# Four edits around the fourth norm: residual on VectorE, paired output products, rstd rows by transposes, gates ahead of the first scaled tile

**Profiler page.** One profiled execution on the slowest core, in us unless ns is written; L12 is line 12 of the kernel. 1 busy time (PEld: TensorE's weight loads), 2 busy tenths in 40 slices (PEclk: granted clock), 3 DMA queues, 4 the chain that ended last, 5 costly groups with the idle time before them and its releaser, 6 DMA issues.

```text
span 108.2 us, 1852 instructions; the slowest of 8 cores (103.9 to 108.2 us)
## 1 busy us (share of the span) xinstructions
PE 93.3 (86%) x500; PEld 74.4 (69%) x500; DVE 48.1 (44%) x117; ACT 32.3 (30%) x75; POOL 30.4 (28%) x45
## 2 busy tenths in 40 slices
PE   4509994966999999999979999899999998999940
PEld 1107862745777867888958878699998896767820
DVE  0000077783999972002581501476215718642262
ACT  2200065201362332137111542421446017732000
POOL 5005992090899900004160100024200200000040
PEclk9999999998599999999999999999999999999999
DMA  0999999999920000000000000000000000000002
GB/s 3 219 210 281 354 348 309 324 407 355 329 96 7 0 0 3 6 0 0 0 0 0 0 0 0 6 0 3 0 0 0 6 0 0 0 0 6 0 0 97
DMA packets 2128, 9.11 MB, mean 84 GB/s; under 512 B 253, under 2 KB 663, under 8 KB 1431
## 3 DMA queue, kind: packets, MB, share of 16 engines
q1 hardware_dynamic: 1911, 8.42, 23.8%
q10 hardware_dynamic: 208, 0.58, 2.5%
HBM read 8.74 MB, written 0.26 MB: 83 GB/s over the span
## 4 chain that ended last, share of the span: by engine, by line
PE 71%; DVE 7%; DMA 7%; issue 6%; ACT 3%; POOL 2%; POOLq 1%; DVEq 1%; ACTq 0%
PE D L912 12%; PE U L901 10%; DMA x<-d_x 7%; PE M L834 5%; PE M L1112 5%; PE T L1112 4%; PE M L901 4%; PE D L1032 4%; PE M L957 3%; PE M L1010 3%; PE T L821 3%; POOL stack L410 2%; PE T L1032 2%; PE U L1032 2%; PE M L965 2%
## 5 line engine op out<-in xcount | busy, mean ns | idle before, releaser
L398 POOL TENSOR_TENSOR rstd<-mv,mhalf 128x2 f32<-128x2 f32 (+1 forms) x9 | 6.3, 706 | 54.0 <-DVE mv L647 54.0
L912 PE MATMUL D<-dn_w,r 128*128 128x256 f32 x64 | 16.5, 385 | 0.3 <-ACT r L524 0.3
L901 PE MATMUL U<-x1T,up_w 128*128 128x256 f32 x44 | 13.2, 433 | 0.7 <-DVE x1T L597 0.7
L912 PEld LDWEIGHTS D<-dn_w,r 128*128 128x128 f32 x64 | 11.7, 190 | 2.3 <-issue 0.8
L901 PEld LDWEIGHTS U<-x1T,up_w 128*128 128x128 f32 x44 | 9.0, 214 | 2.6 <-issue 0.9
L834 PE MATMUL M<-x 128*128 128x256 f32 x16 | 5.9, 548 | 4.1 <-DMA x<-d_x 4.1
L623 DVE SCALAR_TENSOR_TENSOR stage<-stage 128x512 f32<-128x512 int32 x8 | 9.2, 1160 | 0.0
L834 PEld LDWEIGHTS M<-x 128*128 128x128 f32 x16 | 4.5, 290 | 6.0 <-issue 5.0
L524 ACT ACTIVATE r<-U,cols 128x256 f32<-128x256 f32 x11 | 5.2, 473 | 11.2 <-PE U L901 11.1
L602 DVE TENSOR_REDUCE nmx<-M 128x1 f32<-128x256 f32 x2 | 0.8, 424 | 12.5 <-PE M L834 12.5
L410 POOL TENSOR_TENSOR stack<-late,stack 48x512 fp32r<-48x512 f32 (+2 forms) x5 | 6.3, 1259 | 0.3
(11 more groups left out here) (184 smaller groups left out, 175.6 us busy)
## 6 DMA issues: line engine op xcount, KB each, us to landing
stage<-d_q SPq DMA_DIRECT2D x3, 1024.0 KB, 14.4
mup<-d_moe_up SPq DMA_DIRECT2D x1, 1280.0 KB, 20.9
mdn<-d_moe_dn SPq DMA_DIRECT2D x1, 1280.0 KB, 24.7
stage<-d_q SPq DMA_DIRECT2D x2, 512.0 KB, 10.3
l<-d_l SPq DMA_DIRECT2D x1, 520.0 KB, 19.0
x<-d_x SPq DMA_DIRECT2D x2, 256.0 KB, 7.3
late<-d_lora ACTq DMA_DIRECT2D x1, 480.0 KB, 6.9
rows<-d_rows SPq DMA_DIRECT2D x1, 256.0 KB, 18.2
```

Source lines behind the costliest of these rows:

```text
L398: g.tensor_tensor(rstd[n][:, at], mv[n][:, at, 1], mhalf[:, 0:at.stop - at.start], ALU.pow).then_inc(ln_r[n], 1)
L901: op = mm(u_bank(n), up_w[:, t, k * P:(k + 1) * P], x1T[:, t, half(h)], start=t == 0, stop=t == DT - 1, skip_group_check=True)
L912: return mm(presum(2, 2 * h + c), rbuf[n % RING][:, tok(c)], dn_w[:, k, :], start=k == 0 and (c == 0 or h == 1), stop=k == HT - 1, skip_gr ...
```

**Timings so far.**

- median of 3 runs: 110.34 us
- the profiled execution: its own time, span of its slowest core: 109.76 us, 108.2 us
- granted TensorE clock, mean of core 1 (the slowest): 0.984
- TensorE matmul, VectorE, ScalarE, GpSimd busy: 86%, 44%, 30%, 28%
- scan's last part (line 726): 81.99 to 83.00 us
- residual products of the fourth norm (line 883): 80.96 to 82.07 us
- state products of the first two hidden groups (line 1045): 1.08 us of the chain
- one hidden group, x2n by expert weights (line 1032): 0.89 to 1.01 us of the chain
- row of the fourth norm's rstd on TensorE (line 1055): from 88.27 us
- last expert products on TensorE end: 103.95 us

**Computes.**

```python
x = _layernorm(x + _L0_attn_ref(x))          # norm 1
x = _layernorm(x + _L0_ffn_ref(x, ...))      # norm 2, gives x2n
x = _layernorm(x + _L1_attn_ref(x, ...))     # gives x3
x = _layernorm(x + _L1_ffn_ref(x, ...))      # output

# _L1_attn_ref: x_norm is the norm of a gated shift of x ("third norm" of the kernel)
k, v = x_norm @ W_key.T, x_norm @ W_value.T  # 64 wide
wkv = exp(-u * sigmoid(k)) * v
state = state * w + wkv                      # scan over 512 tokens
output = states @ W_output.T                 # 64 -> 256

# _L1_ffn_ref: 8 experts of width 128, top 2, and a shared one of width 256
logits = xf @ gate_w;  gates = softmax of the top 2
h = gelu(xf @ w1[e] + b1[e]);  routed = sum_e gates[e] * (h @ w2[e] + b2[e])
shared = gelu(xf @ shared_w1 + shared_b1) @ shared_w2 + shared_b2
```

**Modification.** Four edits. (1) The identity products `resid.4` go; VectorE adds x2n to the output product and writes the sum to SBUF, and the statistics and ScalarE's scaling read it there. (2) The two output products, which both had their 64 rows in the lower partitions and shared a bank, now lie on different halves of the partitions (the second reads the copy of the states that ScalarE had already been making, and a second copy of the centred weight) and write different banks. (3) The rows of rstd (`rbc.0`, `rbc.1`, `rbc4`) are made by transposes in place of products with the identity. (4) In the orders, `logitsS` and two state products stand before the output products, `rbc4` and four state products before the last two hidden groups, and VectorE's `gates` and `gates_write` before `hmul.0`.

```diff
 pe:
-    ... h.0.4 rbc.1 h.1.0 logits resid.4.0 resid.4.1 h.1.1
-    outp.0 outp.1 logitsS hS.0.2.1.3 h.1.2 h.1.3 h.1.4 rbc4 hS.4.6.5.7 hS.8.9 gT resid.5.0 resid.5.1 gbc.0 ...
+    ... h.0.4 rbc.1 h.1.0 logits h.1.1
+    logitsS hS.0.2 outp.0 outp.1 hS.1.3 h.1.2 rbc4 hS.4.6.5.7 h.1.3 h.1.4 hS.8.9 gT resid.0 resid.1 gbc.0 ...
 dve:
-    ln_sum.4.0 ln_sum.4.1 ln_aggr.4.0 ln_aggr.4.1 gating gate_scale hmul.0 gates gates_write hmul.1 hmul.2 egate.0 ...
+    residual.0 residual.1 ln_sum.4.0 ln_sum.4.1 ln_aggr.4.0 ln_aggr.4.1 gating gate_scale gates gates_write hmul.0 hmul.1 hmul.2 egate.0 ...

-        wo_all, wo_mean, woc = sb("wo_all", [S, D]), sb("wo_mean", [S, 1]), sb("woc", [S, D])
+        wo_all, wo_mean, woc = sb("wo_all", [P, D]), sb("wo_mean", [P, 1]), sb("woc", [P, D])

 presum:
-            b = {..., 4: Mb[0], 5: (Mb[0], Tb[1])[s % 2]}[n]
+            b = {..., 4: (Mb[0], Tb[1])[s % 2], 5: (Mb[0], Tb[1])[s % 2]}[n]

 x3_step:
-                a.activation(x3[:, o, :], presum(4, o), ACT.Copy, scale=rstd[4][:, o:o + 1]).then_inc(ln[4], 1)
+                a.activation(x3[:, o, :], x3[:, o, :], ACT.Copy, scale=rstd[4][:, o:o + 1]).then_inc(ln[4], 1)

 ln_sum:
+                elif n == 4:
+                    dve.wait_ge(x3_sum, s + 1)
+                    src = x3[:, s, :]

+            def residual(o):
+                dve.wait_ge(out_ps, o + 1)
+                dve.wait_ge(x2n_out, o + 1)
+                v.tensor_tensor(x3[:, o, :], presum(4, o), x2n[:, o, :], ALU.add).then_inc(x3_sum, 1)

 resid:
-                if n == 4:
-                    pe.wait_ge(x2n_out, 2)
-                    pe.wait_ge(kvn_done, 2)
-                    src = x2n[:, s, :]
-                ...
-                mm(presum(n, s), ident, src, start=s == 0 or n == 5, stop=False, skip_group_check=True)
+                pe.wait_ge(ln[4], 2)
+                pe.wait_ge(r4_sb, 1)
+                mm(presum(5, s), ident, x3[:, s, :], start=True, stop=False, skip_group_check=True)

 rbc:
-                    op = mm(rbc_bank(h)[:, tok(c)], rstd[3][:, s:s + 1].to_broadcast((P, P)), ident, start=c == 0, stop=c == 1,
-                            skip_group_check=True)
+                    op = nc.tensor.transpose(rbc_bank(h)[:, tok(c)], rstd[3][:, s:s + 1].to_broadcast((P, P)), ident)

 outp:
-                mm(presum(4, o), states[0:S, HALF + o * P:HALF + (o + 1) * P], woc[:], start=False, stop=True,
-                   skip_group_check=True).then_inc(out_ps, 1)
+                pe.wait_ge(kvn_done, 2)
+                pe.wait_ge(*copied("x2T", 3))
+                if o:
+                    pe.wait_ge(st_up, 1)
+                at = states_hi[S:2 * S, P:2 * P] if o else states[0:S, HALF:HALF + P]
+                mm(presum(4, o), at, woc[o * S:(o + 1) * S, :], start=True, stop=True, skip_group_check=True).then_inc(out_ps, 1)

 rbc4:
-                    op = mm(Tb[1][:, tok(o)], rstd[4][:, o:o + 1].to_broadcast((P, P)), ident, start=o == 0, stop=o == 1,
-                            skip_group_check=True)
+                    op = nc.tensor.transpose(Tb[1][:, tok(o)], rstd[4][:, o:o + 1].to_broadcast((P, P)), ident)
```

More of the change, by code:

```diff
@@ L49 @@
     up.14 down.13 up.15 down_last.0 down_last.1
-    h.0.0 y2T.2 y2T.3 h.0.1 shift.3 shift.2 h.0.2 y3T.3 y3T.2 h.0.3 kv.1 x2T.3 h.0.4 rbc.1 h.1.0 logits resid.4.0 resid.4.1 h.1.1
-    outp.0 outp.1 logitsS hS.0.2.1.3 h.1.2 h.1.3 h.1.4 rbc4 hS.4.6.5.7 hS.8.9 gT resid.5.0 resid.5.1 gbc.0 gbias edown.0 edown.1 gbc.1 edown.2 edown.3
+    h.0.0 y2T.2 y2T.3 h.0.1 shift.3 shift.2 h.0.2 y3T.3 y3T.2 h.0.3 kv.1 x2T.3 h.0.4 rbc.1 h.1.0 logits h.1.1
+    logitsS hS.0.2 outp.0 outp.1 hS.1.3 h.1.2 rbc4 hS.4.6.5.7 h.1.3 h.1.4 hS.8.9 gT resid.0 resid.1 gbc.0 gbias edown.0 edown.1 gbc.1 edown.2 edown.3
     gbc.2 edown.4 edown.5 gbc.3 edown.6 edown.7 edown_last.0 edown_last.1
@@ L68 @@
     ln_sum.3.3 ln_sum.3.2 ln_aggr.3.3 ln_aggr.3.2 kvn.1 wkv.1 scan.1
-    ln_sum.4.0 ln_sum.4.1 ln_aggr.4.0 ln_aggr.4.1 gating gate_scale hmul.0 gates gates_write hmul.1 hmul.2 egate.0 hmul.3 egate.1 hmul.4
+    residual.0 residual.1 ln_sum.4.0 ln_sum.4.1 ln_aggr.4.0 ln_aggr.4.1 gating gate_scale gates gates_write hmul.0 hmul.1 hmul.2 egate.0 hmul.3 egate.1 hmul.4
     egate.2 egate.3 ln_sum.5.0 ln_aggr.5.0 ln_sum.5.1 ln_aggr.5.1 ln_apply.5.0 ln_apply.5.1
@@ L234, in build_program @@
             sem(n) for n in ("wo_summed", "wo_done", "wo_ps", "wo_t", "comp_ps", "comp_sb"))
+        x3_sum = sem("x3_sum")
         x2n_out, st_up, rbc4_ps, r4_sb, h_mul, h_gelu, h_gate = (
@@ L299, in presum @@
                 return (Mb[1][:, D:2 * D], Mb[1][:, 0:D], Mb[0][:, 0:D], Mb[1][:, 0:D])[s]
-            b = {1: (Mb[0], Tb[1], Mb[1], Mb[1])[s], 2: Db[s == 2], 4: Mb[0], 5: (Mb[0], Tb[1])[s % 2]}[n]
+            b = {1: (Mb[0], Tb[1], Mb[1], Mb[1])[s], 2: Db[s == 2], 4: (Mb[0], Tb[1])[s % 2], 5: (Mb[0], Tb[1])[s % 2]}[n]
             return b[:, s % 2 * D:(s % 2 + 1) * D]
@@ L375, in wo_centre @@
                 pool.wait_ge(wo_summed, 1)
-                g.tensor_scalar(woc[:], l1[0:S, W_WO:W_GW], wo_mean[:], None, ALU.subtract).then_inc(wo_done, 1)
+                g.tensor_scalar(woc[:], l1[:, W_WO:W_GW], wo_mean[:], None, ALU.subtract).then_inc(wo_done, 1)
             def x2n_step(s):
@@ L469, in wo_mean_step @@
                 act.wait_ge(ld_l1, 16)
-                a.activation(wo_all[:], l1[0:S, W_WO:W_GW], ACT.Copy, scale=1.0 / D, accum_out=wo_mean[:]).then_inc(wo_summed, 1)
+                a.activation(wo_all[:], l1[:, W_WO:W_GW], ACT.Copy, scale=1.0 / D, accum_out=wo_mean[:]).then_inc(wo_summed, 1)
             def wo_copy():
@@ L636, in ln_sum @@
                     src = (x2 if n == 2 else y3)[:, s, :]
+                elif n == 4:
+                    dve.wait_ge(x3_sum, s + 1)
+                    src = x3[:, s, :]
                 else:
-                    dve.wait_ge(*{1: (attn_ps, (1, 2, 4, 4)[s]), 4: (out_ps, 2), 5: (moe_ps, NU - 1 + s)}[n])
+                    dve.wait_ge(*{1: (attn_ps, (1, 2, 4, 4)[s]), 5: (moe_ps, NU - 1 + s)}[n])
                     src = presum(n, s)
@@ L789, in _ @@
                         "ln_sum": ln_sum, "ln_aggr": ln_aggr, "ln_apply": ln_apply, "centre": centre, "y2": y2_step,
-                        "keep": keep_step, "keep_scale": keep_scale, "y3": y3_step,
+                        "keep": keep_step, "keep_scale": keep_scale, "y3": y3_step, "residual": residual,
                         "kv_consts": kv_consts, "kvn": kvn_step, "wkv": wkv_step, "scan": scan, "gating": gating,
@@ L869, in attn, with resid @@
                 op.then_inc(attn_ps, 1)
-            def resid(n, s):
-                if n == 4:
-                    pe.wait_ge(x2n_out, 2)
-                    pe.wait_ge(kvn_done, 2)
-                    src = x2n[:, s, :]
[L878 to L882, removed]
-                mm(presum(n, s), ident, src, start=s == 0 or n == 5, stop=False, skip_group_check=True)
+            def resid(s):
+                pe.wait_ge(ln[4], 2)
+                pe.wait_ge(r4_sb, 1)
+                mm(presum(5, s), ident, x3[:, s, :], start=True, stop=False, skip_group_check=True)
             def up(n):
@@ L995, in wo_turn @@
                 for t in range(DT):
-                    op = nc.tensor.transpose(Mb[1][:, t * S:(t + 1) * S], woc[:, t * P:(t + 1) * P], cols[0:S, C_ID:C_ID + S])
+                    op = nc.tensor.transpose(Mb[1][:, t * S:(t + 1) * S], woc[0:S, t * P:(t + 1) * P], cols[0:S, C_ID:C_ID + S])
                 op.then_inc(wo_ps, 1)
```

**Estimate beforehand.** TensorE was taken to set the pace, broken by one chain through the scan. It reaches the gates at 90.79 - 0.48 - 0.65 - 0.24 + 1.4 = 90.8 us against 91.23, 0.4 us earlier: 109.95 us, range 109.4 to 110.5.

**After the run.** Change in run time: +1.8%.

The kernel after takes 112.6 us (median of 4 runs, 111.86 to 120.55), the kernel before 110.28 us in the same session. The ratio is 1.0177, 95% interval 1.0136 to 1.0219: about 1.9 us slower, where 0.4 us faster was forecast. The profiled execution took 112.42 us, its slowest core 110.9 us.

The account below looks back on a forecast made before the run.

Parts of the forecast that it names:

- the residual products: Identity products filling TensorE's wait for the scan: their removal saves nothing and becomes idle time; the wait had been 0.18 us.
- TensorE's own work after the scan: After the scan to the gates' transposes: TensorE busy except 1.4 us idle, reaching them at 90.8 us against 91.23.
- the paired output products: Two output products after the scan, side by side on array halves: 0.45 us instead of 1.10, saving 0.65.
- the row by transposes: Rows of rstd on TensorE: two transposes take 0.22 us against 0.46 for two fp32 products, saving 0.24 each.
- waiting for rstd: TensorE before the fourth norm's row: there at +3.1 us from the scan's end, rstd at +4.4; idles 1.4 us.
- The chain to rstd: From the scan's end: output products end +1.6 us, VectorE additions +2.5, statistics to rstd take 1.9, rstd at +4.4.
- the strongest way to the other side: VectorE and GpSimd chain brings rstd 0.7 us later, TensorE idles 2.1 us, time 110.65 us; chance of slower 0.18.
- gained ahead of the scan: Before the scan ends: transposes for the row pairs of half 0 and half 1 take 0.48 us off.
- The gates' wait of 0.44 us: TensorE's wait for VectorE's gates goes: moved ahead, they are ready about +6.6 us after the scan, before TensorE arrives.

**Why the prediction was wrong.**

It was forecast that the kernel would get 0.4 us faster, 109.95 us; it got 1.8% slower, 112.6 us against 110.3. The range ended at 110.5 us.

**The main cause: the residual products were said to save nothing and to become idle time, and that idle time was put at no cost.** That they save nothing was right, and the idle time was not harmless. These two identity products took 1.1 us of TensorE's time between the logits and the last hidden group ahead of the scan's end, and so kept it at work until shortly before the scan was done. Without them its wait there went from 0.18 to 1.15 us, and after this wait the granted clock fell to 0.5 of full speed (1.2 GHz) on six of eight cores, while TensorE was the engine that sets the pace. Moving only the residual to VectorE, in the kernel before, took 1.0186 of its time (1.0159 to 1.0212), with seven cores at half clock for some us; the same kernel with two unused products in the wait took 1.001 (0.9983 to 1.0037) with none. There the clock cost a core 1.6 us (23.47 against 21.87 from the scan's end to the output norm) or 3.2 us (25.08). In the whole change it cost 0.3 to 0.4 us on four cores, where the slow stretch covered the wait for rstd, and 2.0 us on two, and the time is that of the slowest core. The Trainium skill, "TensorE: Matmul & The Clock Gate", section "What's actually happening", says that a gate sets the array's clock by how busy TensorE has recently been. The trace agrees: 1.00 ahead of the wait, 0.50 behind it, and 1.00 throughout when the wait is filled.

**TensorE's own work after the scan was mis-sized, which was the larger miss at full clock.** The forecast was that TensorE would reach the transposes of the gates 8.3 us after the scan's end: 6.9 us of work (7.79 before, less 0.65 for the paired output products and 0.24 for the row by transposes) and 1.4 us of waiting for rstd. At full clock it took 9.54 us: 8.42 of work and 1.12 of waiting.

- The pairing was to save 0.65 us, as the pair was put at 0.45 us. No run shows the 0.45. The second output product began 0.55 us after the first in place of with it, and the pair took 1.21 us from its first start to its last end (82.11 to 83.32). From the scan's end to the first hidden group behind the output products it took 2.82 us against 2.48 before, and still 2.76 with the wait filled and the row late: about 0.3 us more, not 0.65 less. The logits took 0.40 us ahead of the state products, where they had been half hidden among them, and the first four state products, cut in two by the output pair, no longer ran as one sequence.
- The row by transposes did save its 0.23 us: from its start to the next product 0.54 us before (88.27 to 88.81) and 0.31 with the row late (86.99 to 87.30). The two together cancel: with the wait filled and the row late the work from the scan to the gates is 7.78 us, before it was 7.79.
- The early row made the work longer still. Making it late, with the wait filled, took 22.92 to 21.22 us from the scan's end to the output norm, 1.70 us, of which 1.12 is the wait and 0.58 is work: with the early row the state products stand between hidden groups, with a further break of 0.33 us in the weight loads.

**The chain to rstd was a little longer than counted.** rstd was counted to end 4.4 us after the scan and ended at 4.86. The output products, now behind the logits and two state products, were counted to end at 1.6 us after the scan and ended at 2.46; VectorE's first addition began at 2.09. The additions themselves (0.42 us each) and the 1.9 us from statistics to rstd were right. TensorE then waited 1.12 us, where 1.4 was forecast, since it too came later. So the strongest way to the other side that was named, rstd 0.7 us later and TensorE idle for 2.1 us, did not happen.

**What held.** A row by transposes costs 0.23 us against 0.46, and 0.50 us was gained ahead of the scan, forecast 0.48. The gates' wait of 0.44 us vanished, as forecast: they were ready 6.8 us after the scan (forecast 6.6). These two are the gain that is left when both losses are mended: with the wait filled and the row late the kernel took 108.87 us against 109.82, ratio 0.9896 (0.9827 to 0.9965).

**The sum of the loss.** At full clock the change costs 22.97 - 21.70 - 0.50 = 0.8 us; the early row alone costs 1.7 us there, and the rest of the change gives 0.9 us back. The clock adds up to 2.0 us on a core. The cores don't end together, so not all of this shows in the time: two cores lost 2.0 us to the clock, and one of them ended after 108.8 us, the other, the slowest of all, after 110.9. Filling the wait alone took the ratio from 1.0177 to 1.0117 (1.0055 to 1.0178), and putting the row late alone to 1.008 (1.0049 to 1.0112); together they took it under 1. Which of the two made a given microsecond on a slow core can't be split further, as the low stretch and the wait overlap there.

**What to carry to other kernels.**

Work that fills a wait of TensorE may be worth keeping even when another engine could produce its result at no cost in time: price the idle time that its removal leaves by the granted clock behind it, and look at every core, since the slowest sets the time. Before a consumer is moved ahead in TensorE's order, count when its input is ready from the last of all producers, and leave enough independent work between. Count two products on different halves of the array as running together only when a trace shows starts that coincide.

**What the runs showed of the hardware that was not expected.**

A wait of 1.15 us, in a stretch where TensorE was otherwise busy, was followed by half clock on six of eight cores in the kernel after and on seven in two others; with 0.29 us no core lost its clock there, in four kernels with a filler or the residual products. No wait between these two lengths was tried. The clock did not fall in the wait: TensorE had been at work again for 1.7 to 2.5 us when it did in the kernel after, and for 0.5 to 2.2 us in the kernel before with only the residual moved to VectorE. That last kernel gave three outcomes on its eight cores, 21.87, 23.47 to 23.49 and 25.07 to 25.08 us from the scan's end to the output norm: no low stretch, a short one and one twice as costly. Why a core falls into one or another was not tried.

State products on different halves of the array started 0.04 us apart (81.51 and 81.55 us on core 4 of the kernel after), while the two output products started 0.55 us apart, though the copy of the states that the second needs was ready at 81.36 us. The Trainium skill, "TensorEngine Tiling (Array Packing)", section "Key Properties", says that different tiles can load weights and multiply in parallel. The state products agree; the output products, each of which raises a semaphore and stands alone on its half, did not behave so. Whether either of these is the cause was not tried, and it stays open.
